# Two graph attention layers on one core: all attention weights turned by DMA, biases as matmuls, new orders of work

### What does this kernel compute?

```python
h = jnp.maximum(_layernorm(x, axis=-1), 0.0)
x = x + _L0_gnn_ref(h, adj, ...)      # 12 heads of 32
h = jnp.maximum(_layernorm(x, axis=-1), 0.0)
x = x + _L1_gnn_ref(h, ..., adj)      # 6 heads of 64

# L0: additive attention, gated
h = jnp.einsum('bnd,ade->bane', feat_in, W)
th = jnp.tanh(h)
attn = attn_src + jnp.swapaxes(attn_dst, 2, 3)          # th times w_src, th times w_dst
attn = jnp.where(attn >= 0, attn, LEAKY_ALPHA * attn)
attn = jax.nn.softmax(jnp.where(mask, -999.0, attn), axis=-1)
feat_out = jax.nn.elu(jnp.einsum('banm,bame->bane', attn, h) + b)
gate = jax.nn.sigmoid(feat_in @ H_w.T + H_b)
return gate * feat_out + (1.0 - gate) * feat_in

# L1: scaled dot products
q, k, v = _heads(x @ Wq + bq), _heads(x @ Wk + bk), _heads(x @ Wv + bv)
scores = jnp.einsum('bhqd,bhkd->bhqk', q, k) / np.sqrt(HEAD_SIZE)
probs = jax.nn.softmax(scores + bias, axis=-1)
ctx = jnp.einsum('bhqk,bhkd->bhqd', probs, v)
return ctx @ Wf + bf
```

### What does the change do?

The second layer's weights are split into f16 parts (`p1n`: the high part by ScalarE, the low part by VectorE), turned by one DMA transpose of 12 tiles, and multiplied with values in two f16 parts (`vp`) in three passes a head. The biases of gate and output come as a matmul of 96 rows ahead of a projection's nine; the gate's tanh reads PSUM, and VectorE's addition for it and GpSimd's `x1b` go. The source and key columns are laid out so that two operations write them and one DMA of 24 rows carries the keys, in place of three. GpSimd takes the low part of `p0n` and the high part of `h0`; VectorE takes the low part of `hp` and `eh`. The PSUM banks are shared out anew, and each engine's order is new, with some stages a step later. Core of the diff (moved blocks, setup and indices left out):

```diff
-        vp = sb("vp", [P, 3, HEADS, DH + 1])
+        vp = sb("vp", [P, 3, 2, HEADS, DH + 1], F16)
-        p1T = sb("p1T", [P, 2, HP, KC, N])
+        p1n = sb("p1n", [P, 2, 2, HEADS, N], F16)
+        p1T = sb("p1T", [P, 2, 2, HEADS, N], F16)
...
-        B_G, B_HH, B_SD, B_ZZ, B_PV0, B_QK = 1, 0, 4, 5, 5, 6
-        B_V, B_S, B_P1T, B_PV1, B_O = 4, 2, 2, 4, 5
+        B_G, B_HH, B_SD, B_ZZ, B_PV0 = 0, 3, 2, 2, 1
+        B_QK, B_V, B_S, B_PV1, B_O = 6, 5, 6, 1, 5
...
 # SyncE
-                    for n in range(3):
-                        sp.dma_start(rows_d[32 * n + 24:32 * n + 26, g % 2],
-                                     sdT[96 + 2 * AB * n:96 + 2 * AB * (n + 1), g % 2, :]).then_inc(dst_flat[g % 2], 16)
+                    sp.dma_start(rows_d[9:96:16, g % 2], sdT[0:96:4, g % 2, :]).then_inc(dst_flat[g % 2], 16)
+                if 0 <= t - 8 < NB:
+                    g = t - 8
+                    after(sp, "p1_lo", g)
+                    sp.dma_start_transpose(p1T[:, g % 2].rearrange("p q a n -> p (q a) n"),
+                                           p1n[:, g % 2].rearrange("p q a n -> p (q a n)")).then_inc(p1T_moved[g % 2], 16)
...
 # GpSimd
-                    nc.gpsimd.tensor_tensor(eh[:, g % 2, :], fexp[:, g % 2, :], hq[:, g % 4, :], ALU.subtract).then_inc(s["eh"], 1)
-                    nc.gpsimd.tensor_tensor(x1b[:, g % 4, :], x1[:, g % 4, :], bfr[:], ALU.add).then_inc(s["x1b"], 1)
-                    nc.gpsimd.tensor_tensor(hp[:, g % 3, 1, :, 0:E], hp32[:, g % 2], hp[:, g % 3, 0, :, 0:E], ALU.subtract).then_inc(s["hp_lo"], 1)
+                    nc.gpsimd.tensor_copy(h0n[:, g % 2, 0], h0[:, g % 3, :]).then_inc(s["h0_hi"], 1)
+                    nc.gpsimd.tensor_tensor(p0n[:, g % 2, 1], lk[:, g % 3, 0:2 * AB, :], p0n[:, g % 2, 0], ALU.subtract).then_inc(s["p0Ta_lo"], 1)
...
 # ScalarE
-                    nc.scalar.activation(gb[:, g % 4, :], gb[:, g % 4, :], ACT.Tanh, scale=0.5).then_inc(s["tg"], 1)
-                    nc.scalar.copy(h0n[:, g % 2, 0], h0[:, g % 3, :]).then_inc(s["h0_hi"], 1)
-                    nc.scalar.copy(p1T[:, g % 2], two_banks(B_P1T, KC)).then_inc(s["p1T"], 1)
+                    nc.scalar.activation(gb[:, g % 4, :], ps[:, B_G, 0:D], ACT.Tanh, scale=fac[:, W_G:W_G + 1]).then_inc(s["tg"], 1)
+                    nc.scalar.copy(p1n[:, g % 2, 0], p1[:, g % 2].rearrange("p b c n -> p (b c) n")).then_inc(s["p1_hi"], 1)
...
 # VectorE
-                    nc.vector.scalar_tensor_tensor(gb[:, g % 4, :], ps[:, B_G, 0:D], inv[:, W_G:W_G + 1], hbr[:], ALU.mult,
-                                                   ALU.add).then_inc(s["gb"], 1)
-                    nc.vector.tensor_tensor(p0n[:, g % 2, 1], lk[:, g % 3, 0:2 * AB, :], p0n[:, g % 2, 0], ALU.subtract).then_inc(s["p0Ta_lo"], 1)
+                    nc.vector.scalar_tensor_tensor(vp[:, g % 3, 1, :, 0:DH], ps[:, B_V, 0:D].rearrange("p (h e) -> p h e", e=DH), fac[:, W_V:W_V + 1], vp[:, g % 3, 0, :, 0:DH], ALU.mult,
+                                                   ALU.subtract).then_inc(s["v_lo"], 1)
+                    nc.vector.tensor_tensor(hp[:, g % 3, 1, :, 0:E], hp32[:, g % 2], hp[:, g % 3, 0, :, 0:E], ALU.subtract).then_inc(s["hp_lo"], 1)
+                    nc.vector.tensor_scalar(mx1[:, g % 2], mx1[:, g % 2], LN_PS, None, ALU.add).then_inc(s["mx1s"], 1)
+                    nc.vector.tensor_tensor(eh[:, g % 2, :], fexp[:, g % 2, :], hq[:, g % 4, :], ALU.subtract).then_inc(s["eh"], 1)
+                    nc.vector.tensor_tensor(p1n[:, g % 2, 1], p1[:, g % 2].rearrange("p b c n -> p (b c) n"), p1n[:, g % 2, 0], ALU.subtract).then_inc(s["p1_lo"], 1)
+                    nc.vector.tensor_copy(sd_cols(g % 2, 0), sd32[:, g % 2, :].rearrange("p (k n j) -> p k n j", k=2, j=AB)).then_inc(s["sd_hi"], 1)
+                    nc.vector.tensor_tensor(sd_cols(g % 2, 1), sd32[:, g % 2, :].rearrange("p (k n j) -> p k n j", k=2, j=AB), sd_cols(g % 2, 0),
+                                            ALU.subtract).then_inc(s["sd_lo"], 1)
...
 # TensorE
-            def project(dst, xT, w):
+            def project(dst, xT, w, bias=None):
+                if bias is not None:
+                    mm(dst, sel_b[:], bias[:], start=True, stop=False)
...
-                        last = mm(ps[:, B_PV1, h * (DH + 1):(h + 1) * (DH + 1)], p1T[:, g % 2, h % 2, h // 2, :], vp[:, g % 3, h, :],
-                                  start=True, stop=True)
-                        last = nc.tensor.transpose(bank(B_P1T + h % 2)[:, h // 2, :], p1[:, g % 2, h % 2, h // 2, :], ident[:])
+                        last = values_of(ps[:, B_PV1, h * (DH + 1):(h + 1) * (DH + 1)], p1T[:, g % 2, :, h % 2 * KC + h // 2, :], vp[:, g % 3, :, h, :])
...
+                if 0 <= t - 5 < NB:
+                    g = t - 5
+                    loaded(pe, h1T_moved, g, 2)
+                    after(pe, "p1", g - 1)
+                    for m in range(KC):     # queries, then (further on) keys
```

More of the change, by code:

```diff
@@ L26 @@
 S_TOP = 2.0 ** 9
[L28 removed]
+W_H, W_G, W_Q, W_K, W_V, W_F, V0, V1, S_DS, M_GB, M_BF, M_BV = range(12)
 def program(nc, x, adj, W, b, w_src, w_dst, HwT, H_b, Wq, bq, Wk, bk, Wv, bv, Wf, bf, out):
@@ L168, in program @@
         p0Ta_moved = [sem(f"p0Ta_moved{i}") for i in range(2)]
+        p1T_moved = [sem(f"p1T_moved{i}") for i in range(2)]
         h0T_moved = [sem(f"h0T_moved{i}") for i in range(2)]
@@ L261, in _ @@
         def _(pool):
-            for m in (ident, identb, identh, rows_d, sdn):
+            for m in (identb, identh, rows_d, sdn, sel_b):
                 nc.gpsimd.memset(m[:], 0.0).then_inc(setup_pool, 1)
@@ L266, in _ @@
             pool.wait_ge(setup_pool, 5)
-            nc.gpsimd.memset(src_ones, 1.0).then_inc(setup_pool, 1)
+            for i in range(2):
+                nc.gpsimd.memset(sd_ones(i), 1.0).then_inc(setup_pool, 1)
             nc.gpsimd.memset(hp[:, :, 0], 1.0).then_inc(setup_pool, 1)
             nc.gpsimd.memset(hp[:, :, 1], 0.0).then_inc(setup_pool, 1)
[L270 to L273, removed]
+            nc.gpsimd.memset(vp[:, :, 0], 1.0).then_inc(setup_pool, 1)
+            nc.gpsimd.memset(vp[:, :, 1], 0.0).then_inc(setup_pool, 1)
+            pool.wait_ge(setup_pool, 13)
+            count = 13
+            for m in (identb, identh):
                 nc.gpsimd.affine_select(out=m[:], in_=m[:], compare_op=ALU.not_equal, fill=1.0, base=0,
@@ L292, in body @@
                     nc.gpsimd.tensor_tensor(rstd[0][:, g % 2, :], ve[0][:, g % 2, :], mhalf[:], ALU.pow).then_inc(s["rstd0"], 1)
+                if 0 <= t - 3 < NB:
+                    g = t - 3
+                    after(pool, "hq", g)
+                    nc.gpsimd.tensor_tensor(xh[:, g % 4, :], xin[:, g % 6, :], hq[:, g % 4, :], ALU.add).then_inc(s["xh"], 1)
+                if 0 <= t - 6 < NB:
+                    g = t - 6
+                    after(pool, "h1_hi", g)
+                    nc.gpsimd.tensor_tensor(h1n[:, g % 2, 1], h1[:, g % 2, :], h1n[:, g % 2, 0], ALU.subtract).then_inc(s["h1_lo"], 1)
@@ L293, in body @@
+                if 0 <= t - 2 < NB:
+                    g = t - 2
+                    nc.gpsimd.tensor_scalar(hq[:, g % 4, :], h0[:, g % 3, :], 1.0 / HS, 1.0, ALU.mult, ALU.add).then_inc(s["hq"], 1)
+                if 0 <= t - 3 < NB:
+                    g = t - 3
+                    after(pool, "p0Ta_hi", g)
+                    nc.gpsimd.tensor_tensor(p0n[:, g % 2, 1], lk[:, g % 3, 0:2 * AB, :], p0n[:, g % 2, 0], ALU.subtract).then_inc(s["p0Ta_lo"], 1)
                 if 0 <= t - 5 < NB:
@@ L339, in body @@
             def body(t):
-                if 0 <= t - 3 < NB:
-                    g = t - 3
+                if 0 <= t - 6 < NB:
+                    g = t - 6
+                    after(act, "feat", g)
+                    nc.scalar.activation(fexp[:, g % 2, :], feat[:, g % 2, :], ACT.Exp, bias=neg1[:]).then_inc(s["fexp"], 1)
+                if 0 <= t - 7 < NB:
+                    g = t - 7
+                    after(act, "h1", g)
+                    nc.scalar.copy(h1n[:, g % 2, 0], h1[:, g % 2, :]).then_inc(s["h1_hi"], 1)
+                if 0 <= t - 4 < NB:
+                    g = t - 4
                     after(act, "mx0s", g)
@@ L345, in body @@
                     last.then_inc(s["p0a"], 1)
-                if 0 <= t - 5 < NB:
-                    g = t - 5
-                    after(act, "h1", g)
-                    nc.scalar.copy(h1n[:, g % 2, 0], h1[:, g % 2, :]).then_inc(s["h1_hi"], 1)
+                if 0 <= t - 1 < NB:
+                    g = t - 1
+                    after(act, "nmr0", g)
+                    nc.scalar.activation(h0[:, g % 3, :], xin[:, g % 6, :], ACT.Relu, bias=nmr[0][:, g % 2, :],
+                                         scale=rstd[0][:, g % 2, :]).then_inc(s["h0"], 1)
@@ new lines, in body @@
+                if 0 <= t - 8 < NB:
+                    g = t - 8
+                    after(act, "mx1s", g)
+                    for h in range(HEADS):
```

(178 more changed lines are left out.)

440 lines of the change are left out of this document (166 added, 274 removed).

### What does the profiler show before the change?

How to read it: one execution, slowest core, us unless ns; L and a number is a source line. 1 busy time by engine, 2 the same in 40 slices (tenths; PEclk the granted TensorE clock), 3 DMA queues, 4 the chain that set the end, 5 groups by cost and what they waited for, 6 DMA issues and landing times.

```text
span 1916.7 us, 54557 instructions
## 1 busy us (share of the span) xinstructions
PE 1839.5 (96%) x21126; PEld 1373.7 (72%) x21126; DVE 1708.4 (89%) x4013; ACT 1776.0 (93%) x4353; POOL 1303.4 (68%) x1567
## 2 busy tenths in 40 slices
PE   0689999999999999999999999999999999999998
PEld 0267777777777777777777777777777777777776
DVE  6699999999999999999999999999999999999984
ACT  0699999999999999999999999999999999999993
POOL 3467676776777776767767767767677677677662
PEclk7799999999999999999999999999999999999999
DMA  3366666766667666667666666676666766667753
GB/s 108 73 119 123 133 123 128 133 118 134 129 123 134 125 129 132 122 128 131 121 130 133 123 132 126 127 135 117 133 129 121 134 128 126 131 123 127 132 106 74
DMA packets 753889, 237.31 MB, mean 124 GB/s; under 512 B 717536, under 2 KB 752864, under 8 KB 753632
## 3 DMA queue, kind: packets, MB, share of 16 engines
q1 hardware_dynamic: 753632, 233.83, 64.1%
HBM read 31.61 MB, written 25.17 MB: 30 GB/s over the span
## 4 chain that ended last, share of the span: by engine, by line
PE 92%; DVE 3%; ACT 2%; DMA 2%; issue 1%; POOL 1%; SPq 0%; POOLq 0%; DVEq 0%; ACTq 0%
PE ps L645 14%; PE ps L648 13%; PE ps L646 13%; PE ps L682 9%; PE ps L698 6%; PE ps L711 4%; PE ps L750 4%; PE ps L667 3%; PE ps L664 3%; PE ps L661 3%; PE ps L740 3%; PE ps L743 3%; PE ps L737 3%; PE ps L695 2%; PE ps L713 2%; PE ps L640 2%
## 5 line engine op out<-in xcount | busy, mean ns | idle before, releaser
L300 POOL TENSOR_TENSOR eh<-fexp,hq 128x384 f32<-128x384 f32 x128 | 208.7, 1630 | 228.7 <-DVE fexp L546 228.7
L344 ACT ACTIVATE lk<-lk,mx 128x128 f32<-128x128 f32 x1024 | 312.2, 394 | 0.0
L645 PE MATMUL ps<-whi,h0T 128*128 128x384 f16 x768 | 253.9, 331 | 35.2 <-DMA h0T<-h0n 35.2
L646 PE MATMUL ps<-wlo,h0T 128*128 128x384 f16 x768 | 252.5, 329 | 0.0
L307 POOL TENSOR_TENSOR h0n<-h,h0n 128x384 f16<-128x384 f32 x128 | 117.3, 916 | 192.8 <-ACT h0n L390 192.8
L385 ACT ACTIVATE p<-ps,mx 128x128 f32<-128x128 f32 x768 | 211.8, 389 | 1.7 <-DVE mx L533 1.7
L494 DVE SCALAR_TENSOR_TENSOR qkT<-ps,inv,qkb 128x768 f32<-128x768 f32 x128 | 130.2, 1017 | 86.9 <-PE ps L667 86.9
L682 PE MATMUL ps<-vp,p1T 128*128 128x65 f32 x1536 | 196.1, 277 | 0.9 <-ACT p1T L412 0.9
L682 PEld LDWEIGHTS ps<-vp,p1T 128*128 128x128 f32 x1536 | 181.3, 192 | 1.3 <-ACT p1T L412 1.1
L400 ACT ACTIVATE lk<-lk,mx 128x128 f32<-128x128 f32 x512 | 169.2, 449 | 4.6 <-DVE mx L580 4.6
L648 PE MATMUL ps<-whi,h0T 128*128 128x384 f16 x768 | 169.0, 330 | 0.0
(11 more groups left out here) (156 smaller groups left out, 6738.1 us busy)
## 6 DMA issues: line engine op xcount, KB each, us to landing
xin<-in_x SPq DMA_DIRECT2D x128, 192.0 KB, 2.9
out_x<-res SPq DMA_DIRECT2D x128, 192.0 KB, 2.3
rows_d<-sdT SPq DMA_DIRECT2D x384, 2.0 KB
adj<-in_adj SPq DMA_DIRECT2D x16, 128.0 KB, 2.3
h0T<-h0n SPq DMA_TRANSPOSE x128, 2.7
p0Tb<-p0m SPq DMA_TRANSPOSE x128, 3.3
p0Ta<-p0n SPq DMA_TRANSPOSE x128, 4.6
h1T<-h1n SPq DMA_TRANSPOSE x128, 2.9
```

What stands on the lines that cost most here:

```text
L300: nc.gpsimd.tensor_tensor(eh[:, g % 2, :], fexp[:, g % 2, :], hq[:, g % 4, :], ALU.subtract).then_inc(s["eh"], 1)
L344: last = nc.scalar.activation(lk[:, g % 3, h, :], lk[:, g % 3, h, :], ACT.Exp, bias=mx0[:, g % 2, h:h + 1])
L645: mm(dst, xT[:, 0, c, :], whi[:, w, c, :], start=(c == 0), stop=False)
L646: mm(dst, xT[:, 0, c, :], wlo[:, w, c, :], start=False, stop=False)
```

### How fast was the old version?

| | |
|---|---|
| time, median of 3 runs | 1920.3 us (1919.19 to 1921.83) |
| the profiled execution | 1918.69 us, its span 1916.7 us |
| TensorE busy | 1839.5 us (96%) |
| ScalarE busy | 1776.0 us (93%) |
| VectorE busy | 1708.4 us (89%) |
| GpSimd busy | 1303.4 us (68%) |
| DMA queue, share of 16 engines | 64.1% |

### What was predicted before the run?

TensorE's net -91 us and ScalarE's fall to 1702 us leave VectorE fullest and bounding the kernel: 1708.4 us busy plus 53 gives about 1761, at 95% of the span 1854, say 1850 us, range 1810 to 1905.

### What happened to the run time?

New time over old: 1.1884, so slower.

The changed kernel takes 2282.88 us (median of 4 runs, 2282.74 to 2283.09) against 1920.39 us before (four runs, one more than stood above): 1.1884 times as long, 95% interval 1.1869 to 1.1899. It is slower by 362 us, 2.8 us a graph, and far outside the predicted range of 1810 to 1905 us.

What follows compares the result with a forecast made beforehand.

Steps and rivals of the forecast that it cites:

- the VectorE term: VectorE gives away 2.20 us a graph and gains 2.61: net +53 us, from 1708.4 to about 1761 us.
- 95% of the span: VectorE as fullest engine, with three engines close and new cross waits: 1761 / 0.95 = 1854, say 1850 us.
- The 1024-wide subtraction: In the VectorE sum: given away by VectorE, booked as 1216 ns of the 2.20 us a graph saved.
- the path moved onto it: Claim that VectorE becomes the fullest engine, about 1761 us, and the path moves there from TensorE.
- 91 were forecast: TensorE: 249 us of f32 passes and transposes go, at most 115 and 43 us are added; net about -91.
- The rival that was named: Shared PSUM banks and longer DMA queue: 0.9 us waiting a graph gives about 1965 us; slower: 0.14.

### Why was the prediction wrong?

**Main cause.** VectorE's instructions are held by GpSimd's. After the change seven of VectorE's instructions begin, in most graphs or in some, while GpSimd is reading SBUF, and stand until GpSimd's instruction ends. The largest: GpSimd's new 1024-wide low part of the first layer's weights (2.55 us) holds a VectorE subtraction of 24 columns, which takes 2.04 us in place of 0.20. With GpSimd's wide instructions cut to one column, and the work of VectorE, its order, the PSUM banks and the DMA transposes left as they were, the kernel took 1864.26 us in place of 2282.88, and VectorE was busy for 1744.2 us in place of 2169.7.

**The step that failed: the VectorE term.** The prediction summed VectorE to 1761 us from lengths of the old trace, and put 95% of the span on it. The sum was right for an engine that nothing holds: 1744.2 us in the kernel with GpSimd's wide instructions cut, whose time of 1864.26 us is close to the 1850 that was forecast. What was wrong was to take an instruction's length in one order as its length in another, and to give the time that VectorE spends held no term. The 1024-wide subtraction was booked as 1.22 us saved on VectorE, and GpSimd, busy for 68% of the span before, got no term at all. In the new place it cost VectorE 1.84 us a graph on a single instruction of 24 columns. VectorE was busy for about the forecast 95% of the span in either kernel (95 and 94%), but that the path moved onto it came true by luck: the holds put it there. With GpSimd's wide instructions cut, 70% of the chain lies on ScalarE and 2% on VectorE.

**What the price consists of.** By mean length against the shortest in the same trace: 1.84 us for the 24-column subtraction, 0.50 for an addition on 6 columns, 0.32 for a cast of 24, and 0.17 to 0.23 each for four instructions of 384 and 768 columns. Together 3.4 us a graph, 440 us over 128 graphs; with GpSimd's wide instructions cut, the kernel got back 419. Against these 3.4 us stand the change's own savings, so the net loss is 2.8 us a graph.

**It is a hold, not a shared bandwidth, and it hangs on reading.** With the 1024 columns cut into four instructions of 256, the same bytes, for which GpSimd took 58 us more over the run, the 24 columns took 0.66 us and the kernel 2073.78 us. With two fills of 2.12 us in its place, which read nothing, they took 0.21 us and the kernel 2009.67 us. So the time that VectorE stands goes neither with the bytes nor with GpSimd's busy time, but with the one reading instruction in front. The Trainium skill states both, in "SBUF — State Buffer", section "Who interferes with whom": a VectorE instruction with two SBUF inputs contends with a GpSimd instruction that reads SBUF and not with one that only writes it, and whichever comes second blocks until the first is done. The runs agree with it: 0.66 us beside quarters, 0.21 us beside fills. By that section of the Trainium skill the move of a 1024-wide read to GpSimd has a price for VectorE. The same section of the Trainium skill says that `copy`, `cast` and `tensor_scalar` can contend as well when they run in a two-port mode. In which mode they ran here no run shows, but a one-input cast (0.18 us alone, 0.50 at the median) and a one-input addition (0.15 and 0.84) do end 0.06 and 0.03 us behind a GpSimd instruction. Not everything is held: VectorE's multiplication of 384 columns that reads PSUM (`feat`) began inside GpSimd's `p0m` in 124 of 128 graphs and took 598 to 610 ns in all of them; before the change a 512-wide reduction began inside GpSimd's `x1b` in 122 graphs and took 671 to 682.

**Why the old order did not pay it.** GpSimd was busy for 1303.4 us before too, but VectorE lost little to it: mean less shortest, summed over all the lines that VectorE repeats for each graph, is 0.4 us a graph before and 3.7 after. The pairs met otherwise: of GpSimd's two longest steps one ran beside VectorE instructions that read PSUM, and in the other GpSimd was the one to wait. Rows of the kernel before: first all 128 of that other step (shortest, median and longest in ns), then one graph in order of engine (start and length in us):

```profile
L300 POOL TENSOR_TENSOR eh<-fexp,hq x128: 995/1651/1657, 82.9 to 1882.5; 128x384 f32<-128x384 f32 x128
...
1204.09 1.65 POOL L300 TENSOR_TENSOR eh<-fexp,hq 128x384 f32<-128x384 f32 x1 [1.76 <-DVE fexp L546]
...
1212.66 1.16 POOL L327 TENSOR_TENSOR p0m<-lk,p0m 128x512 f16<-128x512 f32 x1
...
1203.93 0.95 DVE L551 TENSOR_TENSOR ths<-th,w_ds 128x768 f32<-128x768 f32 x1
...
1212.09 1.02 DVE L494 SCALAR_TENSOR_TENSOR qkT<-ps,inv,qkb 128x768 f32<-128x768 f32 x1 [0.69 <-PE ps L667]
1213.02 0.61 DVE L500 SCALAR_TENSOR_TENSOR gb<-ps,inv,hbr 128x384 f32<-128x384 f32 x1
```

`p0m` (1.16 us) runs beside two VectorE instructions that read PSUM, and none of the three is longer than elsewhere. `eh` begins while VectorE's `ths` runs and takes 1.65 us, against 0.995 at its shortest: there GpSimd waited, off the path (GpSimd has 1% of the chain). The change moved `eh` onto VectorE, where the wait is on the path. So the old trace did hold the sign, in a GpSimd row, and in a small VectorE row too: a subtraction of 12 columns that met GpSimd's `h0n` took 273 ns at the median and 138 at its shortest.

**The clock adds to it.** While VectorE is held, TensorE waits for it: 244.3 us in all for VectorE's `qkT`, where it waited 0.4 us before the change. In some graphs the granted clock then falls. In one graph after the change TensorE was busy for 3.08 of 5.50 us and was then granted 0.55 over 3.0 us, mostly the lower level of 1.2 GHz. That graph and the next one, from one 24-column subtraction to the next (length, busy time of TensorE, weight loads, VectorE, ScalarE and GpSimd, granted clock, DMA):

```profile
403.05:420.96 17.91, 15.49 (x182) 10.57 (x183) 17.06 (x33) 13.67 (x34) 10.48 (x12) 0.90 0.71 127
420.96:437.60 16.64, 13.20 (x157) 8.91 (x153) 16.64 (x33) 13.79 (x35) 11.17 (x12) 1.00 0.75 125
```

Of the 109 graphs that are neither among the first nor the last nine, 37 were below full clock, at about 0.90, and took 17.8 us on average; the others took 16.6. By that the clock cost an estimated 43 us of the 362. Before the change none of the 109 was below full clock. The clock also hid a gain: with the 1024-wide subtraction put back on VectorE, VectorE's busy time fell by 80.6 us, as forecast from the holds, but the kernel took 2291.82 us, at a mean granted clock of 0.893 against 0.952. Of its 109 graphs 108 ran at about 0.90 and took 17.1 us on average; the one at full clock took 15.85, less than the 16.65 of a full-clock graph after the change. That is one graph, so the size of this gain is not well known. Why the same TensorE wait of 2.11 us is followed by full speed in one graph and by half in another stays open.

**What was right.** The f16 value passes, the transposes by DMA and the biases on TensorE, taken together, did lighten TensorE: it was busy for 1717.0 us in the kernel with GpSimd's wide instructions cut, against 1839.5 before, 122 us less where 91 were forecast. The rival that was named, queries and scores on the same PSUM banks and a longer DMA queue, is not the main cause: both were unchanged in the kernel of 1864.26 us. There ScalarE leads (70% of the chain). That kernel leaves out most of GpSimd's work, so it is a bound for the new order and not a version of it.

### What carries over to other kernels?

Before moving an elementwise step to GpSimd because it has idle time, look at what VectorE will run beside it: a long GpSimd instruction that reads SBUF can hold a VectorE instruction of 24 columns for 2 us, while reductions and PSUM readers passed it here. In a profile such a hold is no idle time; look for a group whose mean is many times its shortest, or whose time does not go with its columns, and for a GpSimd instruction that ends just before it does. If the step must be on GpSimd, cut it into short instructions: four in place of one took 209 us off this kernel, though not enough to bring it back to the time before.

### What was not expected of the hardware?

- A VectorE instruction of 24 columns lasted 2037 ns on average and 197 alone, and one of 6 columns 652 and 154: in these two the hold did not go with the width of the one that is held, but with how long GpSimd's instruction still had to run.
- Four GpSimd subtractions of 256 columns take 3.1 us (4 x 781 ns) where one of 1024 takes 2.55, and the kernel is still 209 us faster: VectorE, which came second, waited for one of the four only (0.66 us on average).
- The granted clock fell behind a wait and not in it: with the subtraction back on VectorE it stood at 1.00 over 3.90 us in which TensorE was busy for 1.78, and at 0.71 and 0.59 over the next 5.0 us, which TensorE filled almost wholly.
